# The last layer norm's bf16 operands, made per column block instead of per half

**Profiler page.** How to read it: one execution, slowest core, us unless ns; L and a number is a source line. 1 busy time by engine, 2 the same in 40 slices (tenths; PEclk the granted TensorE clock), 3 DMA queues, 4 the chain that set the end, 5 groups by cost and what they waited for, 6 DMA issues and landing times.

```text
span 3365.4 us, 32939 instructions; the slowest of 8 cores (3360.6 to 3365.4 us)
## 1 busy us (share of the span) xinstructions
PE 2983.1 (89%) x13632; PEld 1338.6 (40%) x13632; DVE 509.5 (15%) x1119; ACT 457.9 (14%) x879; POOL 125.4 (4%) x240
## 2 busy tenths in 40 slices
PE   0787676766999999999999996999999999999994
PEld 0332333332444444444444442444444444444441
DVE  1343535263220000000000014221000000000014
ACT  0121212122111010000000002111000000010002
POOL 0000000000000000000000000000000000000000
PEclk9867585857999999999999998999999999999997
DMA  6403040301444434444444432544444444444341
GB/s 113 75 21 71 26 75 10 78 1 42 78 76 82 75 75 75 77 78 79 78 77 75 75 75 51 98 77 82 78 78 76 75 75 75 75 75 77 74 81 57
DMA packets 46504, 235.27 MB, mean 70 GB/s; under 512 B 6805, under 2 KB 7190, under 8 KB 24598
## 3 DMA queue, kind: packets, MB, share of 16 engines
q0 software_dynamic: 34768, 216.02, 35.3%
q1 hardware_dynamic: 11590, 17.14, 1.5%
HBM read 440.76 MB, written 8.39 MB: 133 GB/s over the span
## 4 chain that ended last, share of the span: by engine, by line
PE 86%; DVE 5%; DMA 4%; ACT 2%; issue 2%; SPq 1%; DVEq 0%; ACTq 0%; POOLq 0%
PE PS L1004 25%; PE PS L964 25%; PE PS L906 12%; PE PS L1037 6%; PE PS L587 3%; PE PS L658 2%; PE PS L778 2%; PE PS L612 2%; PE PS L661 2%; PE PS L738 1%; DMA CVR<-cvr 1%; DMA PB<-wqk 1%; DMA PB<-wvr 1%; PE PK L964 1%; PE PK L1037 1%
## 5 line engine op out<-in xcount | busy, mean ns | idle before, releaser
L964 PE MATMUL PS<-AB,PB 128*128 128x512 bf16 x3968 | 856.8, 379 | 0.0
L1004 PE MATMUL PS<-AA,PB 128*128 128x512 bf16 x3968 | 856.8, 379 | 0.0
L1004 PEld LDWEIGHTS PS<-AA,PB 128*128 128x128 bf16 x3968 | 388.0, 98 | 468.5
L964 PEld LDWEIGHTS PS<-AB,PB 128*128 128x128 bf16 x3968 | 387.9, 98 | 468.5
L906 PE MATMUL PS<-X1T,PB 128*128 128x512 bf16 x2048 | 452.1, 385 | 15.1 <-ACT TMPA L919 9.2
L906 PEld LDWEIGHTS PS<-X1T,PB 128*128 128x128 bf16 x2048 | 201.9, 99 | 265.8 <-issue 31.0
L1046 DVE SCALAR_TENSOR_TENSOR AA<-PK,S3C,X1T 128x512 f32<-128x512 f32 x4 | 2.8, 747 | 1796.6 <-PE PK L1037 1796.6
L587 PE MATMUL PS<-AA,PB 128*128 128x512 bf16 x512 | 118.6, 395 | 98.4 <-ACT GCC L345 84.3
L1037 PE MATMUL PS<-AB,PB 128*128 128x512 bf16 x896 | 193.7, 379 | 0.0
L658 PE MATMUL PS<-QTILF,SB 64*64 64x128 bf16 x256 | 74.9, 293 | 125.3 <-DVE VTILF L705 52.0
L1011 ACT ACTIVATE AB<-PS,S2HC 128x512 bf16<-128x512 f32 x124 | 78.4, 683 | 778.0 <-PE PS L1004 778.0
(11 more groups left out here) (134 smaller groups left out, 1192.9 us busy)
## 6 DMA issues: line engine op xcount, KB each, us to landing
PB<-h1p POOLq DMA_DIRECT2D x64, 1024.0 KB, 8.2
PB<-h2p POOLq DMA_DIRECT2D x64, 1024.0 KB, 8.6
PB<-w POOLq DMA_DIRECT2D x64, 512.0 KB, 5.0
PB<-wqk POOLq DMA_DIRECT2D x16, 1024.0 KB, 10.0
PB<-w3p POOLq DMA_DIRECT2D x16, 1024.0 KB, 8.2
XRS<-xT SPq DMA_DIRECT2D x32, 256.0 KB, 2.6
PB<-wvr POOLq DMA_DIRECT2D x8, 1024.0 KB, 8.2
AA<-xT POOLq DMA_DIRECT2D x1, 4096.0 KB, 34.2
```

The lines of the kernel that those rows point to most:

```text
L964: h.matmul(bk, PB[sl][:, c * 128: c * 128 + 128], ub(c, th * 512, 512), start=(c == 0), stop=(c == 31)), 1)
L1004: h.matmul(bk, PB[sl][:, c * 128: c * 128 + 128], h1b(c, th * 512, 512), start=(c == 0), stop=(c == 31)), 1)
```

**Old kernel.**

| | before |
|---|---|
| time of 4 runs, us | 3894.99, 3368.03, 3368.66, 3712.17 (median 3540.42) |
| time of the profiled execution, us | 3367.03 |
| its span, slowest core, us | 3365.4 (cores 3360.6 to 3365.4) |
| PE busy, us | 2983.1 (89%) |
| DVE busy, us | 509.5 (15%) |
| ACT busy, us | 457.9 (14%) |
| last matmul of the down projection starts before, us | 3304.1 |
| granted clock of TensorE, mean of a core | 0.92 |

**Task.**

```python
x = L0_attn_x                                   # (8, 2048, 1024)
x = _layernorm(x + attn(x))                     # linear attention with decay, 16 heads
h = silu(tlin(x, w1)) * tlin(x, w2)             # 1024 -> 4096
h = gelu(tlin(h, h1))                           # 4096 -> 4096
h = gelu(tlin(h, h2))                           # 4096 -> 4096
x = _layernorm(x + tlin(h, w3))                 # 4096 -> 1024
```

**Patch.** For the second block, ScalarE no longer waits for the last eviction. It waits for the eviction of each panel of the down projection (`outevac`, now handed on in `ffn_state`) and makes copy and square of that panel's column block, for both halves, in four instructions of 128x512. Only the two squares of the last column block count up the semaphore, and the statistics of both halves wait for the count after both of them. The tiles that are read and written are the same as before. The first block, and `layer_norm` itself, stay as they are.

```diff
             prev_varf = ffn_state.get("ln2_pvf", 0)
             yTr = yT.rearrange("(c p) t -> p c t", p=128)
-            cfg = {
...
-            }
-            pre = {th: None for th in ths}
+            pre = None
             if tb == 1:
-                P.wait("s", "v", out_v_tb)
+                oev = ffn_state["outevac"]
                 P.wait("s", "t", prev_tstats)
-                for th in ths:
-                    bin_, brb, bsqb = cfg[th][2]
-                    P.emit("s", lambda h, bin_=bin_, brb=brb: h.copy(brb, bin_))
-                    P.emit("s", lambda h, bin_=bin_, bsqb=bsqb: h.activation(bsqb, bin_, AF.Square), 1)
-                    pre[th] = P.cnt["s"]
+                for oc in range(8):
+                    P.wait("s", "v", oev[oc])
+                    for th in ths:
+                        si = r2b(oc, th * 512, 512)
+                        if th == 0:
+                            rd, sd = rb2(oc), sqb2(oc)
+                        else:
+                            rd = X1T[:, oc * 2048 + tb * 1024: oc * 2048 + tb * 1024 + 512]
+                            sd = X1T[:, oc * 2048 + tb * 1024 + 512: oc * 2048 + tb * 1024 + 1024]
+                        P.emit("s", lambda h, si=si, rd=rd: h.copy(rd, si))
+                        P.emit("s", lambda h, si=si, sd=sd: h.activation(sd, si, AF.Square),
+                               1 if oc == 7 else 0)
+                pre = P.cnt["s"]
             for th in ths:
                 P.wait("s", "v", out_v_tb)
                 if tb == 1 and th == 0:
                     P.wait("v", "qs", P.cnt["qs"])
-                ro, src, blk, sin = cfg[th]
+                if th == 0:
+                    ro = outf
+                    src = (rb2, sqb2)
...
                 v_out, _vf2, svl = layer_norm(
...
-                    bulk=blk, s_stat_pre=pre[th],
+                    bulk=blk, s_stat_pre=pre,
...
             ffn_state["out_v"][tb] = out_v
+            ffn_state["outevac"] = dict(outevac)
```

More of the change, by code:

```diff
@@ L846, in do_ln2 @@
                     P.wait("v", "qs", P.cnt["qs"])
-                ro, src, blk, sin = cfg[th]
+                if th == 0:
+                    ro = outf
+                    src = (rb2, sqb2)
+                    blk = (AAf[:, 0:8192].rearrange("p (c t) -> p c t", c=8)[:, :, 0:512],
+                           AAa[:, 24576:28672].rearrange("p (c t) -> p c t", c=8),
+                           AAa[:, 28672:32768].rearrange("p (c t) -> p c t", c=8))
+                    sin = AAf[:, 8192:12288].rearrange("p (c t) -> p c t", c=8)
+                else:
+                    ro = lambda oc: r2b(oc, 0, 512)
+                    src = ((lambda oc, tb=tb: X1T[:, oc * 2048 + tb * 1024: oc * 2048 + tb * 1024 + 512]),
+                           (lambda oc, tb=tb: X1T[:, oc * 2048 + tb * 1024 + 512: oc * 2048 + tb * 1024 + 1024]))
+                    blk = (AAf[:, 0:8192].rearrange("p (c t) -> p c t", c=8)[:, :, 512:1024],
+                           X1T[:].rearrange("p (c t) -> p c t", c=8)[:, :, tb * 1024: tb * 1024 + 512],
+                           X1T[:].rearrange("p (c t) -> p c t", c=8)[:, :, tb * 1024 + 512: tb * 1024 + 1024])
+                    sin = AAf[:, 0:8192].rearrange("p (c t) -> p c t", c=8)[:, :, 0:512]
                 v_out, _vf2, svl = layer_norm(
```

**Predicted.** One dependent chain after the last panel, from last DVE eviction to stores, sets the end. ScalarE's 4.8 us and the clock's 0.5 us make 5.3 us off 3368.0 and 3368.7 us: 3363 us, range 3358 to 3367.

**Outcome.** Change in run time: -0.17%.

| | before | after |
|---|---|---|
| median of all runs, us | 3368.66 (57 runs) | 3363.49 (37 runs) |
| ratio after / before, 95% interval | | 0.9983 [0.9978, 0.9989] |
| span of the profiled execution by core, us | 3360.6 to 3365.4 | 3348.4 to 3364.2 |
| mean span of its 8 cores, us | 3363.10 | 3356.68 |

The kernel became faster by 0.17%, or 5.7 us of 3368.66 (3.7 to 7.4 us by the interval). That is clear of the noise and far inside 2%. The two medians differ by 5.17 us. The ratio leaves out the executions in which a die ran at a lower clock; the medians are over all.

The account below looks back on a forecast made before the run.

Parts of the forecast that it names:

- The first term: End of second token block: ScalarE's copy and square mostly move behind earlier panels, taking 4.8 us off the final chain.
- Two instructions of 7.26 us replaced by four of about 2.5 us: Before the first statistics matmul: two 128x4096 instructions give way to the last block's four 128x512, 4.8 us less.
- The second half costs nothing on the path of the kernel before: Second half's two instructions run beside the first half's chain; its matmuls start at 3328.26 us, released by DVE.
- The clock as a small term: Sixteen statistics matmuls: with a 4 us gap, part may run at the upper clock, saving 0 to 3 us, likeliest 0.5.
- The way to the other side: ScalarE's reads and writes slow the projection's 110 us of matmuls by a tenth: +11 against -5 us, about 3374 us.

**Why the prediction was right.**

The prediction was 3363 us, between 3358 and 3367; the median came to 3363.49. Of the forecast 5.3 us, 4.8 were to come from ScalarE's work (ACT in the trace) and 0.5 from TensorE's clock. The first term was right for the reason given. The second came out near its forecast, but the runs don't settle that it was there at all.

**The main cause.** The last layer norm's bf16 copy and square of the first half stood on the chain that ends the kernel. Making them behind each panel of the down projection took 4.93 us off it: from the end of the last panel to the first statistics matmul 8.87 us before and 3.94 after, the same on all eight cores within 0.01 us, against a forecast of 4.8. The whole tail shrank from 61.38 to 55.92 us. With the same short instructions left behind the last eviction, this gap was 10.17 us, the tail 62.73, and the kernel was no faster than before (ratio 1.0003 [0.9992, 1.0013]). So the gain of the gap is the overlap, and neither the shorter instructions nor their order.

**Two instructions of 7.26 us replaced by four of about 2.5 us.** Right. It was 7.26 us from ACT's start to the first statistics matmul and is 2.34 now: 2.20 for the four instructions and 0.14 to the matmul. The 2.5 was read from a pair of activations of that shape in another stage, 1.26 us with PSUM as their source; the pair here took 1.16. A copy or square of 128x512 takes 0.60 to 0.63 us and the next one starts 0.51 to 0.53 us later. The Trainium skill, page "ScalarE: Activation LUTs", section "What ACT_TABLE_LOAD costs", gives 186 ns plus 0.833 ns per element for an ACTIVATE with immediate scale and bias, and an overlap of about 93 ns between neighbours; for 512 elements an estimate by it is 0.61 us each and 0.52 us apart, and the trace agrees (0.63 us for a square, whose neighbour starts 0.51 to 0.53 us later).

**The second half costs nothing on the path of the kernel before.** Right. In a kernel with its operands made by two long instructions behind the first half's early ones, and a count of its own for each half, its statistics were still released by DVE (5.84 us after its square had ended, on the core read), and the tail was not longer but shorter than the changed kernel's (54.21 us against 55.92). Of the 1.71 us, 0.74 are the gap's, on every core; 0.85 are the statistics', mainly by three cores on which the clock stayed up. In the changed kernel the second half's last copy and square are on the path, because both halves wait for one count; the prediction had counted these two instructions in.

**The clock as a small term, 0 to 3 us and likeliest 0.5.** It lies inside its bounds, and that it lies near the 0.5 is no proof of it: the sixteen matmuls up to the first evaluation took 6.08 us before and 5.69 after, means of cores that spread from 5.19 to 6.54 and from 5.22 to 6.73, so the 0.39 us can be chance. The prediction let part of the sixteen matmuls run at the upper level because the gap is shorter. But the clock is at 2.4 GHz to the last panel's end and still falls to 1.2 GHz in the gap when this is 3.94 us long (granted clock 0.95 over the gap, 0.71 over the matmuls on the slowest core). With TensorE kept busy by matmuls that nobody reads, the same stretch took 3.79 us in either kernel: 2.29 us less than before the change, 1.90 us less than after. In the kernel before that alone shortened the tail by 2.06 us, to 59.32; so the clock isn't the cause of the measured gain, though keeping it up would have been worth over a third as much (2.06 of 5.46 us).

**The way to the other side, ScalarE slowing the projection's matmuls.** It did not happen: the first and the last of the eight panels' evictions are 96.69 to 96.70 us apart on every core before, and after on seven of eight; on the eighth it is 96.83.

Together the tails give 4.93 + 0.39 + 0.15 = 5.46 us (rounded), against a forecast of 5.3, and the times 5.7 us (3.7 to 7.4). The 4.93 alone would have kept the forecast well inside its range; that the sum agrees to 0.2 us is in part luck, since 0.54 us of it lies within the spread of the cores.

**What to carry to other kernels.**

At the end of a kernel, look for work that waits for the last tile but needs each tile only: done behind each tile, on an engine that idles there, it leaves only the last tile's share on the path. Here ScalarE had nothing else to do in the projection, and 11.62 of 13.81 us per panel are still idle. It pays even though the shorter instructions cost more in sum (1.3 us more for one half, when all of them came late). Give what is needed first its own count, and put what is needed later behind it; a common count puts both on the path (0.74 us here, too little to be seen in the total). Where TensorE's clock has time to fall in the gap, its price is a second, separate term (2.29 us before, 1.90 after), and a shorter gap need not give it back.

**What the runs showed that was not expected.**

The granted clock's fall has no fixed place behind the last matmul. With a gap of 3.20 us the level held through gap and matmuls on three cores of one execution (statistics 3.79 to 3.80 us) and fell on the five others (statistics 5.42 to 5.48 us; the first eight matmuls 2.40 to 3.57 us, where they take 1.89 at the upper level); with a gap of 3.94 us the cores took 5.22 to 6.73 us. The Trainium skill, page "TensorE: Matmul & The Clock Gate", section "Part 1: The HAM clock gate", says that the moment of the change depends on where the work lands against a free-running window; the differences between cores with equal gaps agree with it in kind, though no run here shows the window.

When only half of the work was made early, ScalarE's last copy started 0.38 us after the last eviction's end in place of 0.09 us, which it took behind the seven evictions before it; the cause was not found.
